# A vision block on eight cores: two weight high parts instead of five ahead of the keys' squares, a small constant made on GpSimd, and the last 24 weight pieces in three transfers

## The diff under test

ScalarE makes two high parts (pieces 0 and 1) ahead of the keys' squares instead of five; pieces 2 and 3 follow the masked values, 4 and 5 are made within the output stage, 6 and 7 after it. GpSimd multiplies the standard deviation by the small constant itself (`s1`, until now on VectorE), then centres the projection's weights at once, and makes the low part of piece 0 later, with those of pieces 1 to 5. Of the filler matmuls five fewer are issued between the attention products. The last 24 pieces come in three transfers of eight pieces (2 MB) instead of twelve of two.

```diff
--- before.py
+++ after.py
@@ -49,7 +49,7 @@
 
 
 VECS_AFTER = 1
-LOADS = [1] * 8 + [2] * 14
+LOADS = [1] * 8 + [2] * 2 + [8] * 3
 CONSTS_AFTER, HEADS_AFTER, ROWS_AFTER = 1, 5, 9
 ALL_ROWS = 3 * 16
 
@@ -70,7 +70,7 @@
 HI_ACT = EARLY + PAIR
 LO_POOL = EARLY + LATE
 
-WARM = {"start": 7, "slice0": 2, "products": 3, "inverses": 2, "outputs": 3, "conv": 5}
+WARM = {"start": 7, "slice0": 2, "products": 2, "inverses": 1, "outputs": 1, "conv": 4}
 FIXED_AT = 1
 DUMMY_BANK = 1
 GATE_STEPS = 14
@@ -662,7 +662,7 @@
             for k in range(KT):
                 act.wait_ge(hc_ok, k + 1)
                 act.activation((sq[:, 0, :], ps_sq)[k], hc_flat[:, k, :], ACT.Square).then_inc(sq_ok, 1)
-            for m in EARLY[:5]:
+            for m in EARLY[:2]:
                 split_hi(m)
 
             def k_square(t):
@@ -694,7 +694,8 @@
             q_square(0)
             q_square(1)
             values(2)
-            split_hi(EARLY[5])
+            split_hi(EARLY[2])
+            split_hi(EARLY[3])
 
             def raw_outputs(t):
                 act.wait_ge(o_ps, t + 1)
@@ -709,12 +710,14 @@
 
             raw_outputs(0)
             raw_outputs(1)
+            split_hi(EARLY[4])
             act.wait_ge(table, 5)
             middle(0)
             raw_outputs(2)
             middle(1)
+            split_hi(EARLY[5])
+            middle(2)
             split_hi(EARLY[6])
-            middle(2)
             split_hi(EARLY[7])
 
             for k in range(KT):
@@ -798,9 +801,6 @@
             dve.wait_ge(proj_sum_ok, 1)
             dve.tensor_scalar(proj_mean[:, :], proj_sum[:, :], 1.0 / D, None, ALU.mult).then_inc(proj_sum_ok, 1)
             dve.tensor_scalar(proj_less[:, :], proj_sum[:, :], -1.0 / D, None, ALU.mult).then_inc(proj_sum_ok, 1)
-            dve.wait_ge(sd_ok, 1)
-            dve.tensor_scalar(s1[:, :], sd[:, :], ATT_EPS, None, ALU.mult).then_inc(s1_ok, 1)
-
             heads = lambda ap: ap.rearrange("p (h e) -> p h e", e=HD)
 
             def k_positive(t):
@@ -1030,7 +1030,13 @@
 
             pool.wait_ge(var_ok, 1)
             pool.tensor_tensor(sd[:, :], var_e[:, 0, :], half[:, :], ALU.pow).then_inc(sd_ok, 1)
-            low(EARLY[0])
+            pool.wait_ge(sd_ok, 1)
+            pool.tensor_scalar(s1[:, :], sd[:, :], ATT_EPS, 0.0, ALU.mult, ALU.add).then_inc(s1_ok, 1)
+            by_half = w_att[:, W_PROJ, :].rearrange("p (k n) -> p k n", k=KT)
+            pool.wait_ge(proj_sum_ok, 3)
+            for k in range(KT):
+                pool.tensor_scalar(by_half[:, k, :], by_half[:, k, :], 1.0, proj_less[:, k:k + 1],
+                                   ALU.mult, ALU.add).then_inc(proj_c_ok, 1)
 
             heads = lambda ap: ap.rearrange("p (h e) -> p h e", e=HD)
 
@@ -1053,12 +1059,6 @@
             for k in range(KT):
                 pool.wait_ge(q_sq_ok, k + 1)
                 pool.tensor_tensor(q_cube[:, k, :], sq[:, k, :], q_pos[:, k, :], ALU.mult).then_inc(q_cube_ok, 1)
-            by_half = w_att[:, W_PROJ, :].rearrange("p (k n) -> p k n", k=KT)
-            pool.wait_ge(proj_sum_ok, 3)
-            for k in range(KT):
-                pool.tensor_scalar(by_half[:, k, :], by_half[:, k, :], 1.0, proj_less[:, k:k + 1],
-                                   ALU.mult, ALU.add).then_inc(proj_c_ok, 1)
-
             def own_inverses(t):
 
                 n = TI - SKIP[t]
@@ -1072,7 +1072,7 @@
             own_inverses(0)
             own_inverses(1)
             own_inverses(2)
-            for m in EARLY[1:6]:
+            for m in EARLY[:6]:
                 low(m)
             for k in range(KT):
                 pool.wait_ge(x2_lo, k + 1)
```

## What the kernel has to compute

```python
xn = layernorm(h)
q, k, v = split(xn @ w_qkv.T)                      # 16 heads of 16
q = norm_last(relu(q) + 1e-6);  k = norm_last(relu(k) + 1e-6)
q = norm_last(q ** 3);          k = norm_last(k ** 3)
kv = einsum('bhnd,bhne->bhde', k, v)
z = 1.0 / (einsum('bhnd,bhd->bhn', q, k.sum(axis=2)) + 1e-6)
out = einsum('bhnd,bhde,bhn->bhne', q, kv, z)
out = out + conv3_along_tokens(out, w_dwc) + b_dwc
h = h + out @ w_proj.T + b_proj

xn = layernorm(h)
g = gelu(einsum('nd,edh->neh', xn, w1) + b1)       # 8 experts, 512 hidden
y = einsum('neh,ehd->ned', g, w2) + b2
h = h + (y * norm_g[:, None, None]).sum(axis=1)    # norm_g from the gate's largest value
```

## The kernel as it stood

| | us |
|---|---|
| time, median of 3 runs (lowest, highest) | 111.94 (111.58, 112.4) |
| the profiled execution, its own time | 111.76 |
| its span, first to last instruction, core 2 (slowest) | 110.0 |
| spans of cores 0, 1, 3, 4, 5, 6 | 103.7 to 104.4 |
| core 2: granted TensorE clock 0.50 of full speed | all of 27 to 45 us |
| core 4: clock 0.63 in 27 to 30 us, 0.80 in 30 to 33 us | 1.00 in all later stretches |
| core 7: granted clock | 1.00 in all stretches from 24 us on |
| TensorE busy, core 2 | 101.3 (92% of the span) |

### Its profile

How to read it: one execution, slowest core, us unless ns; L and a number is a source line. 1 busy time by engine, 2 the same in 40 slices (tenths; PEclk the granted TensorE clock), 3 DMA queues, 4 the chain that set the end, 5 groups by cost and what they waited for, 6 DMA issues and landing times.

```text
span 110.0 us, 1873 instructions; the slowest of 8 cores (102.5 to 110.0 us)
## 1 busy us (share of the span) xinstructions
PE 101.3 (92%) x663; PEld 83.6 (76%) x663; DVE 63.2 (58%) x167; ACT 53.4 (49%) x115; POOL 62.1 (56%) x77
## 2 busy tenths in 40 slices
PE   6898999953999999999999999999999999999980
PEld 2366553722564865869998999999999999999970
DVE  0237756259411137062189889976468996666351
ACT  5000136588110326053398994887577557665400
POOL 1030007198759800024999999999999999920000
PEclk9999999997555555599999999999999999999999
DMA  3989999999999980000000000000000000000011
GB/s 77 164 249 264 251 317 334 280 285 319 311 296 331 352 298 31 0 0 0 0 6 0 6 0 0 0 0 6 0 0 0 0 0 0 9 0 0 0 57 57
DMA packets 5265, 11.82 MB, mean 108 GB/s; under 512 B 1080, under 2 KB 1800, under 8 KB 5256
## 3 DMA queue, kind: packets, MB, share of 16 engines
q1 hardware_dynamic: 5256, 11.71, 36.1%
HBM read 11.39 MB, written 0.31 MB: 106 GB/s over the span
## 4 chain that ended last, share of the span: by engine, by line
PE 68%; SPq 10%; DMA 8%; DVE 5%; ACT 4%; issue 3%; POOL 1%; DVEq 0%; ACTq 0%
PE ps L390 24%; PE ps L582 23%; DMA w_raw<-w_pieces 8%; SPq L361 5%; PE ps L384 5%; PE ps L562 4%; PE ps L521 4%; PE ps L532 3%; SPq L352 2%; POOL k_cube L1039 1%; PE ps L396 1%; PE ps L494 1%; PE ps L437 1%; PE ps L508 1%; DVE ps L913 1%
## 5 line engine op out<-in xcount | busy, mean ns | idle before, releaser
L1019 POOL TENSOR_TENSOR w_lo<-w_raw,w_hi 128x512 fp32r<-128x512 f32 x18 | 24.1, 1340 | 1.4
L740 ACT ACTIVATE g_hi<-ps,b_sb 128x304 fp32r<-128x304 f32 x32 | 16.4, 513 | 12.5 <-DVE ps L913 12.4
L913 DVE TENSOR_TENSOR ps<-ps,r_bc 128x304 f32<-128x304 f32 x32 | 15.1, 477 | 11.4 <-PE ps L582 8.9
L582 PE MATMUL ps<-x_hi,w_hi 128*128 128x304 f32 x64 | 19.7, 308 | 0.1
L390 PE MATMUL ps<-g_hi,w_hi 128*128 128x304 f32 x64 | 19.6, 306 | 0.2 <-DVE g_lo L984 0.2
L582 PE MATMUL ps<-x_lo,w_hi 128*128 128x304 f32 x64 | 19.5, 304 | 0.0
L582 PE MATMUL ps<-x_hi,w_lo 128*128 128x304 f32 x64 | 19.4, 302 | 0.0
L390 PE MATMUL ps<-g_lo,w_hi 128*128 128x304 f32 x64 | 19.3, 302 | 0.0
L390 PE MATMUL ps<-g_hi,w_lo 128*128 128x304 f32 x64 | 19.3, 301 | 0.0
L742 ACT ACTIVATE ps<-ps,b_sb 128x304 f32<-128x304 f32 x32 | 15.6, 488 | 1.0
L984 DVE TENSOR_TENSOR g_lo<-ps,g_hi 128x304 fp32r<-128x304 f32 x32 | 14.8, 464 | 1.0 <-ACT ps L742 1.0
(11 more groups left out here) (127 smaller groups left out, 136.2 us busy)
## 6 DMA issues: line engine op xcount, KB each, us to landing
w_raw<-w_pieces SPq DMA_DIRECT2D x14, 512.0 KB, 14.5
xl_raw<-xl SPq DMA_DIRECT2D x5, 272.0 KB, 5.8
w_att<-w_pieces SPq DMA_DIRECT2D x4, 256.0 KB, 8.1
w_raw<-w_pieces SPq DMA_DIRECT2D x4, 256.0 KB, 7.5
out<-out_sb SPq DMA_DIRECT2D x2, 152.0 KB, 1.8
xl_raw<-xl SPq DMA_DIRECT2D x1, 144.0 KB, 3.1
xl_raw<-xl SPq DMA_DIRECT2D x1, 128.0 KB, 2.4
con_sb<-consts SPq DMA_DIRECT2D x1, 115.0 KB, 8.1
```

Source lines behind the costliest of these rows:

```text
L582: mm = pe.matmul(ps_hid(m), w, x[:, k, :], start=(start and n == parts[0]), stop=(stop and n == parts[-1]))
L740: act.activation(g_hi[:, m % GBUF, :], ps_hid(m), ACT.Gelu, bias=b1_sb[:, m:m + 1]).then_inc(g_hi_ok, 1)
L913: dve.tensor_tensor(ps_hid(m), ps_hid(m), r_bc[:, :], ALU.mult).then_inc(u_ok, 1)
L1019: pool.tensor_tensor(w_lo[:, m, :], w_raw[:, m, :], w_hi[:, m, :].bitcast(F32), ALU.subtract).then_inc(pool_lo, 1)
```

## Expected

The slowest core's attention stage was taken as the bound. From core 7: 102.5 - 3.1 - 0.2 = 99.2 us of span, plus 1.8 us as time and 1.4 us for a short dip: 102.4 us, range 100.8 to 107.2 us.

## On the chip

Change in run time: -6.8%.

| | before | changed |
|---|---|---|
| time, median of 4 runs (lowest, highest), us | 111.77 (111.58, 112.40) | 104.80 (103.88, 105.88) |
| ratio, 95% interval | | 0.932 (0.913 to 0.952) |
| the profiled execution: its time, slowest span, us | 111.76, 110.0 | 103.88, 102.1 |

What follows compares the result with a forecast made beforehand.

Steps and rivals of the forecast that it cites:

- The last product of keys and values: Attention stage: last product starts near 24.3 us instead of 27.47 us, 3.1 us gained.
- The squares' start: ScalarE, attention stage: with two high parts ahead, the keys' squares start near 18.4 us instead of 21.2 us.
- its own terms: Last product's start: queries' matmuls end at 22.54 us, then 0.4 us each for positive part and square, 0.8 us masked values.
- The constant: Ahead of the keys' squares: it took VectorE 1.24 us and ends near 17.9 us on GpSimd.
- Their price at half clock: Filler matmuls on TensorE: five fewer save 0.45 us each at half clock, 2.2 us on the slow core.
- Their balance at full clock: Five fewer fillers save half as much, mostly eaten by a 0.63 us high part ahead of the middle tap: 0.2 us.
- The core that keeps its clock: Core 7's span: 102.5 us less 3.1 us and 0.2 us, 99.2 us.
- the term that was too small: TensorE clock: 1.4 us added to the time for a short dip on some core.
- That no core would fall for long: TensorE clock: the change closes most gaps between 22.5 and 27.5 us, so no long fall is expected.
- The transfers: Three large weight transfers cost nothing: all bytes land by 41 us, first use near 40 us.
- The way to slower: Fewer fillers let the clock fall later and longer, into the experts' matmuls, costing 5 us and more: 113.5 us.

## Afterwards

### Why the prediction was nearly right, and which steps missed

**Main cause.** The kernel is faster because ScalarE squares the keys before it makes high parts 2 to 4, and no longer behind them and behind the wait for the fifth weight piece. The last product of keys and values moves from 27.47 to 24.73 us, and the long falls of the clock are gone. With the five high parts put back ahead of the squares, and all else as changed, the kernel took 109.26 us against 104.80 us for the changed one (104.34 us on the same chip for a kernel that differs from the changed one only in its transfers), and a core that fell had a mean clock of 0.920 and ended at 106.9 us, while one beside it kept 1.000 and ended at 101.3 us. In 20 runs of kernels with the squares early no core had a long fall; with late squares it came in five of six runs, and in six of seven. Most of the gain is this: the one run of the kernel before without a long fall took 105.13 us, against a median of 111.15 us on that chip.

That the order brings the long fall is shown. That it does so by TensorE's gaps is argued: from 21 to 27 us TensorE was busy for 5.2 to 5.4 us on the cores of the changed kernel and for 3.3 to 4.8 us on those of the kernel before, but seven of these fell and one, busy for 3.54 us, did not. No run filled the gaps with the squares late. Nor does a run part the wait for the fifth piece from the 1.8 us of work of the three high parts.

**The squares' start.** Forecast 18.4 us, measured 18.42 us. The high part that arrived at 20.65 us was indeed what the squares waited for.

**The last product of keys and values.** Forecast 24.3 us, measured 24.73 us: the gain was 2.7, not 3.1 us. The step behind the forecast was wrong: it said that the product is bound by the second token group's keys and by the queries' matmuls, which end at 22.54 us whatever the squares do. The chain that ended last runs through the keys of the third token group instead (changed kernel, core 5; start, duration, engine, what):

```profile
21.24 0.73 POOL k_cube L1045
...
22.00 0.43 DVE k_sum L813
...
22.45 0.03 DVE k_inv L817
...
22.62 0.42 DVE q_pos L822
```

VectorE starts the queries' positive parts when it is done with the reciprocal of the keys' sums (`k_inv`), near 22.6 us; the queries' matmuls happen to end at 22.64 us, so the number came out close by luck. The run with the constant back on VectorE shows it: every core's last product came 0.95 us later against the queries' matmuls (5.26 instead of 4.31 us behind their start), about as much as the squares did (0.98 us). So of what the last product gained against the queries' matmuls on the slowest cores (7.15 us behind their start before, 4.31 us now) about 1.9 us came with the order of the high parts and 0.95 us with the constant. The 0.4 us that the forecast was short lie in the two positive parts, which run one behind the other from 22.62 us on, and in a 0.29 us wait to issue; its own terms add up to 24.1, not 24.3 us (22.54 + 0.4 + 0.4 + 0.8).

**The constant.** On GpSimd it took 0.20 us instead of 1.24 us on VectorE. On VectorE it ran beside GpSimd's low part, which reads SBUF as well. The Trainium skill (SBUF — State Buffer, "SBUF: two separate sides") says that these two engines share one port pair as an exclusive lock, where the VectorE operation is in a two-port mode or has two inputs in SBUF, and that the one that comes second waits out the other's instruction. The trace agrees: in the kernel before the operation ended at 18.74 us, GpSimd's low part, which had begun at 17.45 us and took 1.27 us, at 18.72 us. Which mode the operation was in no run shows.

**The fillers.** Their price at half clock was right (0.45 us forecast, 0.47 us measured each). Their balance at full clock was too small: the five were worth about 0.6 us (from the last product of keys and values to the projection 9.06 us without them, 9.65 us with them, both on cores that kept the clock), not 0.2 us. And in the time of the slowest core their removal brought nothing: with the five put back the kernel took 103.51 us (101.68 to 103.80), no more than the 104.34 us (103.76 to 104.64) of a kernel that differs from the changed one only in its transfers, on the same chip. Taken out of the kernel before alone, they brought 2.2 us (111.15 to 108.90 us), and that in runs with a long fall.

**The core that keeps its clock.** It ended at 98.8 to 99.1 us where 99.2 us was forecast, but by two misses that cancel. On core 7, from which the forecast set out, the last product moved by 2.1 us (27.08 to 24.95 us), not 3.1, and the way from there to the projection shortened by 1.4 us (10.44 to 9.07 us), not 0.2: by the 0.6 us of the fillers, and by a stop of 0.55 us that this core had before and does not have now.

**The clock and the stop: the term that was too small.** That no core would fall for long was right. But for a core without its full clock the forecast had 1.4 us, and it was 3.3 us (102.1 us on the slowest core against 98.8 us); other runs had slowest spans up to 104.1 us, and by this the median missed the forecast by 2.4 us. What the term left out is a stop of TensorE of 0.9 to 1.5 us inside one group of small matmuls, at 31 to 33 us, with no releaser in the profile. Set against core 6, which had no stop, core 5 lost 3.4 us between its last product and its end. Some 2.0 us of them are half clock (the projection's matmuls took 4.20 instead of 2.63 us, the work just ahead of them 0.4 us more), and the other 1.4 us are the stop. With the fillers back one core stopped for 1.30 us and kept its clock, and it lost 1.5 us.

What makes the dips is not the missing fillers as such, and not the gap ahead of the projection: with that gap filled the kernel took 104.88 us and dipped on five cores. They go with the stop. In the profiled executions of all eight kernels 22 cores at full clock stopped for 0.94 us or more, and 20 of them dipped; four more dipped after stops of 0.39 to 0.81 us, and no core without a stop dipped at this place. It is no strict rule: one core stopped for 1.30 us and one for 0.94 us and kept their clocks, and so did eleven cores with shorter stops of 0.19 to 0.75 us.

**What the stop is.** Its place moved from behind the 14th to behind the 10th matmul when four more filler matmuls stood ahead, so it lies at a fixed count of instructions. The kernel before, with as many fillers, has it behind the 10th as well, on the one core that kept its clock and so came there early:

```profile
34.85 0.42 PE L521 MATMUL ps<-q_cube,kv_sb 64*64 64x38 f32 x6 [0.55 <-issue]
```

The DMA view of the changed kernel has one packet of the queue of kind "instruction" shortly before: it starts in 29.5 to 30 us on core 5, which stopped, and in 27.5 to 28 us on core 6, which did not. First the view of core 5, then of core 6, over these half microseconds:

```profile
q1 hardware_dynamic: 10, 0.15, 91.3%
q8 instruction: 1, 0.02, 13.3%
```

```profile
q1 hardware_dynamic: 13, 0.18, 106.4%
q8 instruction: 1, 0.02, 15.9%
```

On all five cores that stopped this packet starts at 29 to 31 us, on the other three before 28 us, while the weights keep the DMA engines over 90% busy (27 to 33 us). In the kernel before it starts at 32 to 35 us, and only core 7 comes to the place before 36 us. The profile does not say which engine's instructions the packet holds. So the likely reading is that TensorE had run out of fetched instructions, whose fetch stood in line with the weights, and that a core meets this when it comes there early. The Trainium skill (Runtime: NRT & Kernel Launch, "Instruction fetch mechanics") says that each engine's instructions come in 16 KiB blocks through a DMA queue of its own, and that crossing a block "is one DMA tail-bump, mostly hidden". If the stop is such a crossing, it was not hidden here: 0.94 to 1.50 us on five of eight cores. This cause was read from the traces; no run took it away, so it is argued and not shown.

**The transfers.** Forecast to bring nothing. With the old twelve transfers the kernel took 104.34 us (103.76 to 104.64), and the changed one 104.80 us on its own chip: no difference to be seen.

**The way to slower.** The prediction's strongest way to a slower kernel would have had the clock fall later and into the experts' matmuls, for 113.5 us (111.9 - 3.1 + 5 and less 0.2 or 2.2 for the fillers is 113.6 or 111.6 us). Short dips did move later, to 32 us, but from 39 us on every core of the changed kernel had clock 1.00.

The Trainium skill (TensorE: Matmul & The Clock Gate, "HAM oscillation — how this bites in real kernels") tells of TensorE being throttled again when its waits are long against its bursts of work. The trace agrees in part: with 2.7 of 6 us idle the clock of core 2 went to 0.87 and then 0.50, with 0.6 us idle it stayed at 1.00, but core 7 was idle for 2.5 us and stayed at 1.00 too.

### What to carry to other kernels

Where an engine's fixed order puts work that hangs on a transfer ahead of work on the chain, move all but the pieces that have surely landed behind the chain: here three high parts, which now cost the chain nothing, had cost it some 1.9 us, and the clock. Then ask which work the chain runs through next: a small operation of 1.24 us on it was worth 0.95 us. A forecast bound that lies within 0.1 us of another is no bound until a run has moved one of them. On eight cores, price the clock by the slowest core, not by one that keeps it, and look first at idle TensorE time ahead of each fall. A change that brings an engine sooner to every point can also bring it sooner to one where something unrelated, here probably its own instructions (argued, not shown), has not arrived.

### What the hardware showed unexpectedly

- TensorE stopped for up to 1.57 us at a place fixed by its instruction count (with the old transfers, core 5), on some cores and not on others of one run.
- The kernel before has two kinds of run. Of 14 runs on the two further chips one took 105.13 us with no long fall on any core, and the others 110 us and above, where one core or more has a mean clock of 0.921 or less. Against a core that kept its clock a long fall costs 7.5 us there (110.0 against 102.5 us) and 5.6 us with fewer fillers (106.9 against 101.3 us).
- One operation on 114x3 elements took 1.24 us on VectorE beside GpSimd's tensor operation, and 0.20 us on GpSimd.
